# Low parts of queries and keys through a second TensorE pass in PSUM, two joined far maxima, and byte masks written in place

**Trace summary.** How to read it: one execution, slowest core, us unless ns; L and a number is a source line. 1 busy time by engine, 2 the same in 40 slices (tenths; PEclk the granted TensorE clock), 3 DMA queues, 4 the chain that set the end, 5 groups by cost and what they waited for, 6 DMA issues and landing times. The chain is left out here.

```text
span 3161.5 us, 47416 instructions
## 1 busy us (share of the span) xinstructions
PE 2900.5 (92%) x11698; PEld 1738.2 (55%) x11698; DVE 2745.8 (87%) x5564; ACT 2166.6 (69%) x4246; POOL 684.0 (22%) x1160
## 2 busy tenths in 40 slices
PE   4599999999999999999999999999999998499998
PEld 4355555555555555555555555555555554255554
DVE  5499999999999999999999999999999999166666
ACT  2377777877777777777777777777777777233332
POOL 0022222222222222222212222222222222133332
PEclk8699999999999999999999999999999999799999
DMA  3322222222222222222222222222222220245442
GB/s 127 98 61 52 53 52 52 53 66 53 53 53 53 53 53 53 66 54 53 53 53 53 53 53 66 52 48 52 51 52 53 53 47 7 55 106 107 105 109 61
DMA packets 183268, 193.22 MB, mean 61 GB/s; under 512 B 20696, under 2 KB 123232, under 8 KB 181984
## 3 DMA queue, kind: packets, MB, share of 16 engines
q1 hardware_dynamic: 181472, 186.12, 24.9%
q0 software_dynamic: 1536, 4.20, 0.3%
HBM read 63.89 MB, written 25.69 MB: 28 GB/s over the span
## 5 line engine op out<-in xcount | busy, mean ns | idle before, releaser
L373 PE MATMUL n_pO<-n_pr,n_va 128*65 128x512 f32 x2048 | 1056.8, 598 | 28.4 <-ACT n_oraw L457 18.3
L451 ACT ACTIVATE n_pr<-n_pT 128x512 f32<-128x512 f32 x1024 | 614.0, 600 | 321.1 <-PE n_pT L359 256.1
L336 PE MATMUL n_pS<-n_ks,n_qs 128*128 128x512 f32 x2048 | 602.0, 416 | 96.0 <-DVE n_fmax L497 59.7
L466 POOL TENSOR_TENSOR n_wX<-n_T,n_C 128x184 f32<-128x184 f32 x512 | 280.9, 549 | 1845.3 <-DVE n_T L504 1411.7
L355 PE MATMUL n_pT<-n_qs,n_ks 128*128 128x512 f32 x1024 | 514.3, 583 | 0.0
L336 PEld LDWEIGHTS n_pS<-n_ks,n_qs 128*128 128x128 f32 x2048 | 359.5, 191 | 192.9 <-issue 137.4
L364 PEld LDWEIGHTS n_pT<-ident,n_zs 128*128 128x128 f32 x2048 | 249.3, 141 | 352.8 <-issue 352.1
L521 DVE COPY_PREDICATED n_X<-n_low_bits,n_X 128x720 f32<-128x720 uint8 (+2 forms) x384 | 416.5, 1085 | 18.8 <-issue 1.0
L373 PEld LDWEIGHTS n_pO<-n_pr,n_va 128*65 128x65 f32 x2048 | 265.0, 137 | 220.5 <-issue 93.0
L521 DVE COPY_PREDICATED n_X<-n_high_bits,n_X 128x608 f32<-128x608 uint8 (+2 forms) x384 | 369.9, 963 | 14.4 <-ACT n_X L411 12.7
L494 DVE TENSOR_REDUCE n_fmax<-n_pS 128x1 f32<-128x512 f32 x512 | 346.6, 677 | 12.1 <-PE n_pS L336 12.0
(11 more groups left out here) (133 smaller groups left out, 3754.1 us busy)
## 6 DMA issues: line engine op xcount, KB each, us to landing
n_ks<-n_hi SPq DMA_DIRECT2D x256, 128.0 KB, 2.4
n_ks<-n_lo SPq DMA_DIRECT2D x256, 128.0 KB, 2.4
n_qs<-n_hi SPq DMA_DIRECT2D x128, 128.0 KB, 2.3
n_qs<-n_lo SPq DMA_DIRECT2D x128, 128.0 KB, 2.4
attnT_scratch<-n_oraw SPq DMA_DIRECT2D x128, 128.0 KB
aT<-attnT_scratch SPq DMA_DIRECT2D x32, 512.0 KB, 4.6
rc<-recip_scratch SPq DMA_DIRECT2D x64, 256.0 KB, 9.1
n_wd<-in_L_attn_Wkv_dram SPq DMA_DIRECT2D x64, 128.0 KB, 2.4
```

What stands on the lines that cost most here:

```text
L336: last = pe.matmul(m.pS[(s * NB + t) % 2][:, half * 512:half * 512 + 512], m.qs[pp][h][:, part * IW + t * 128:part * IW + (t + 1) * 128], ...
L373: pe.matmul(m.pO[0:DH + 1, 0:IW], m.va[pp][:, c, h, :], m.pr[c % RING][:, 0:IW], start=(c == 0), stop=(c == CHUNKS - 1)).then_inc(pv_done, 1)
L451: act.activation(m.pr[c % RING][:, 0:IW], m.pT[c % 2][:, 0:IW], ACT.Exp).then_inc(exp_done, 1)
L466: gp.tensor_tensor(wX[:, t, 0:W], T[:, t, :], C[:, t, 0:W], ALU.subtract).then_inc(w_made, 1)
```

**Starting point.**

- time, median of 3 runs: 3154.23 us (3152.92 to 3157.54)
- profiled execution, its own time: 3163.17 us
- span of the profiled execution: 3161.5 us
- busy over the span: PE, DVE, ACT, POOL: 92%, 87%, 69%, 22%
- busy in 1040 to 1580 us, inside the attention: PE, DVE, ACT, POOL: 514.62, 508.97, 419.63, 112.16 of 540 us
- granted TensorE clock in that stretch: 1.00 of full speed

**Reference program.**

```python
q, k, v = to_heads(h @ Wq), ...              # h: normalised x, N = 1024 tokens
sim = einsum('bid,bjd->bij', q, k) * d ** -0.5
G = sigmoid(sim)
P = minimum(reverse_cumsum(G), 63)           # position of each key
E = einsum('bnc,ct->bnt', q, pos_emb)        # table of 64 positions for each query
w = P - floor(P)
sim = sim + w * E[ceil(P)] + (1 - w) * E[floor(P)]
out = softmax(sim) @ v
```

**Change tried.**

- The DVE function `dve_low`, which formed `lo = raw - hi` from two SBUF copies, is gone. In its place `pe_remainder` adds a matmul of minus the identity (for queries minus eight times the identity, since `hi` is scaled by an eighth) with `hi` onto the projection that is still in `pM`, and `act_remainder` copies the bank to `lo`. The `raw` copy is now made for queries only.
- `dve_top` takes one maximum over all 840 far columns for tiles 0 and 1 of a unit; tiles 2 and 3 keep their two maxima. The joined one waits for both the scores and the copy of the near columns by ACT.
- The mask of the low bits is written over `T3` itself, and the buffer `low_bits` is gone.
- In ACT's slot `act_shift` of tiles 0 and 1 moves from the start of a slot to the end of the one before, and `project(1)` moves from behind `exp(5)` to ahead of `scores(1)`.

```diff
     def place_parts(sp, n, pp, i):
...
-        sp.wait_ge(lo_set, 4 * n + LOWS[i] + 1)
+        sp.wait_ge(proj_set, PJ * n + i + 1)
...
+    def pe_remainder(pe, n, i):
+
+        what, half = USES[i]
+        pe.wait_ge(hi_set, 4 * n + SPLITS[i] + 1)
+        pe.matmul(m.pM[:, :], m.minus["qk".index(what)][:, :], m.hi[half][:, :], start=False, stop=True,
+                  skip_group_check=True).then_inc(lo_mm, 1)
+
...
     def act_bytes(act, g):
 
         act.wait_ge(T_ready, g + 1)
-        ge(act, bits_ready, 2 * g)
+        ge(act, moved, 6 * g)
...
-            act.activation(m.raw[half][:, :], m.pM[:, :], ACT.Copy, scale=scale)
-            last = act.activation(m.hi[half][:, :], m.pM[:, :], ACT.Copy, scale=scale)
+            if what == "q":
+                act.activation(m.raw[half][:, :], m.pM[:, :], ACT.Copy, scale=scale)
+            act.activation(m.hi[half][:, :], m.pM[:, :], ACT.Copy, scale=scale).then_inc(hi_set, 1)
+            return
...
+    def act_remainder(act, n, i):
+
+        what, half = USES[i]
+        act.wait_ge(lo_mm, 4 * n + SPLITS[i] + 1)
+        act.activation(m.lo[half][:, :], m.pM[:, :], ACT.Copy,
+                       scale=DH ** -0.5 if what == "q" else 1.0).then_inc(proj_set, 1)
...
     def dve_top(dve, g, s, t, halves=(0, 1)):
 
         sl = m.pS[(s * NB + t) % 2]
+        if halves == (0, 1):
+            dve.wait_ge(S_ready, g * NB + t + 1)
+            dve.wait_ge(S_read, g * NB + t + 1)
+            dve.reduce_max(m.fmax[s % 2][:, t:t + 1], sl[:, 0:FAR], AX, negate=True).then_inc(S_max, 1)
+            return
...
-        for part, bits in ((m.high_bits, 0x201008), (m.low_bits, 0x040201)):
+        for part, bits in ((m.high_bits, 0x201008), (m.T3, 0x040201)):
             dve.tensor_scalar(part[:, :], m.T3[:, :], bits, None, ALU.bitwise_and).then_inc(bits_ready, 1)
...
-    def dve_low(dve, n, i):
-
-        half = USES[i][1]
-        dve.wait_ge(proj_set, PJ * n + i + 1)
-        dve.tensor_tensor(m.lo[half][:, :], m.raw[half][:, :], m.hi[half][:, :].bitcast(FP32), ALU.subtract).then_inc(lo_set, 1)
...
     PROJECT_AT = (0, 2, 6)
+    SPLIT_AT = (1, 4)
...
@@ PE, slot: behind pe_project, ahead of pe_scores @@
+                if c in SPLIT_AT and pj and SPLIT_AT.index(c) < len(pj[2]) and pj[2][SPLIT_AT.index(c)] in SPLITS:
+                    pe_remainder(pe, pj[0], pj[2][SPLIT_AT.index(c)])
...
@@ ACT, slot @@
             exp(2)
-            if back:
-                act_shift(act, *back, (0, 1))
             project(0)
             exp(3)
+            remainder(0)
             if back:
                 act_shift(act, *back, (2, 3))
             scores(0)
             exp(4)
             if mid:
                 act_round(act, mid[0])
+            project(1)
             scores(1)
             if mid:
                 act_bytes(act, mid[0])
             exp(5)
-            project(1)
+            remainder(1)
             if mid:
                 act_table(act, *mid)
...
             scores(3)
+            if after:
+                act_shift(act, *after, (0, 1))
             exp(8)
...
@@ DVE, slot @@
             top(0)
             top(1)
-            low(0)
             if mid:
                 dve_bits(dve, mid[0])
-            low(1)
             move(5)
```

More of the change, by code:

```diff
@@ L236, in near_attention @@
     loaded, tokens = [sem("loaded_even"), sem("loaded_odd")], sem("tokens")
-    proj_mm, proj_set, lo_set = sem("proj_mm"), sem("proj_set"), sem("lo_set")
+    proj_mm, proj_set, hi_set, lo_mm = sem("proj_mm"), sem("proj_set"), sem("hi_set"), sem("lo_mm")
     placed = [sem("placed_first"), sem("placed_second")]
@@ L243, in near_attention @@
     SHARE = {1: range(0, 1), 2: range(1, 4), 3: range(4, 6), 0: range(6, 8)}
-    LOWS = {0: 0, 1: 1, 4: 2, 5: 3}
+    SPLITS = {0: 0, 1: 1, 4: 2, 5: 3}
     LD = 3 * 16
@@ L257, in near_attention @@
     masks = {bit: part[:, :].bitcast(U8).rearrange("p (t w b) -> p t w b", w=W, b=4)[:, :, :, byte]
-             for part, bits in ((m.high_bits, (3, 4, 5)), (m.low_bits, (0, 1, 2))) for byte, bit in enumerate(bits)}
+             for part, bits in ((m.high_bits, (3, 4, 5)), (m.T3, (0, 1, 2))) for byte, bit in enumerate(bits)}
     def place(s):
@@ L284, in place_parts @@
             ge(sp, logits_ready, UP * CHUNKS * (n - 1))
-        sp.wait_ge(lo_set, 4 * n + LOWS[i] + 1)
+            apart(sp, spare)
+        sp.wait_ge(proj_set, PJ * n + i + 1)
         for h in range(2):
@@ L630, in _ @@
             pe_project(pe, 0, 0, i, 0, 1, 0)
+            if i in SPLITS:
+                pe_remainder(pe, 0, i)
         def turn_of(it, s):
@@ L658, in _ @@
             act_project(act, 0, 0, i)
+            if i in SPLITS:
+                act_remainder(act, 0, i)
         def slot(it, s, g):
@@ L666, in project, with remainder @@
                     act_project(act, pj[0], pj[1], pj[2][k])
+            def remainder(k):
+                if pj and k < len(pj[2]) and pj[2][k] in SPLITS:
+                    act_remainder(act, pj[0], pj[2][k])
             def exp(c):
@@ L721, in _ @@
     def _(dve):
-        for i in LOWS:
-            dve_low(dve, 0, i)
         def slot(it, s, g):
[L726 to L730, removed]
+            front, mid = unit(it, s, g, 0), unit(it, s, g, 1)
             def top(t, *halves):
@@ L777, in _ @@
         load_pair(sp, 1, 1)
-        for i in LOWS:
+        for i in SPLITS:
             place_parts(sp, 0, 0, i)
@@ L818, in __init__ @@
         self.steps = sb("steps", [128, 2 * PTS])
+        self.minus = two("minus", [128, 128], F32R)
         self.identR, self.onesR = sb("identR", [128, 128], F32R), sb("onesR", [128, 128], F32R)
@@ L824, in __init__ @@
         self.T, self.T3 = sb("T", [128, 4 * W]), sb("T3", [128, 4 * W], I32)
-        self.high_bits, self.low_bits = sb("high_bits", [128, 4 * W], I32), sb("low_bits", [128, 4 * W], I32)
+        self.high_bits = sb("high_bits", [128, 4 * W], I32)
         self.zs = [sb(f"zs{i}", [128, 4 * 512]) for i in range(4)]
@@ L899, in _ @@
                 link(dve.memset(last(t), -1000.0))
+            for t in m.fmax:
+                link(dve.memset(t[:, 4:6], -LOWEST))
             link(dve.memset(last(m.wX), 2.0 ** 100))
@@ L902, in _ @@
             link(dve.tensor_copy(m.identR[:, :], consts["ident"][:, :]))
+            for t, factor in zip(m.minus, (-float(DH) ** 0.5, -1.0)):
+                link(dve.tensor_scalar(t[:, :], consts["ident"][:, :], factor, None, ALU.mult))
             link(dve.tensor_scalar(m.onesR[:, :], consts["ident"][:, :], 0.0, 1.0, ALU.mult, ALU.add))
```

**Forecast.** DVE was taken to set the pace, with PE nearly full. With PE at about 19.7 us a unit afterwards and DVE at 19.0, halfway meant 0.55 to 0.6 us a unit, about 74 us: 3080 us, range 3030 to 3140.

**After the run.** New time over old: 0.9977, so close to no change.

The changed kernel took 3150.86 us (median of 15 runs, 3148.76 to 3153.55), the one before 3157.76 us beside it (15 runs). The ratio is 0.9977, with a 95% interval from 0.9969 to 0.9985: 5 to 10 us. The profiled executions differ a little more, 3149.4 us of span against 3161.5.

The account below looks back on a forecast made before the run.

Parts of the forecast that it names:

- DVE sets the pace before the change: Attention stage: DVE, busy 508.97 of 540 us, sets the pace with hardly any idle time; PE waits for its maxima.
- A unit of DVE shrinks by 1.0 us: DVE in attention: one subtraction of 0.726 us gone and 0.28 us from joined maxima, 129 us over 128 units.
- The 0.28 us of the joined maxima: DVE's far maxima: joining two couples of 512 and 328 columns saves 0.28 us a unit, from some 0.14 us fixed each.
- forecast to cost the same as before: DVE's masks, now written in place, were to cost no more and no less than before.
- TensorE's wait for the shift grows by about 0.3 us in three of four slots: PE's transposes wait longer for ACT's shift of tiles 2 and 3, behind its new copy: about 0.3 us.
- 0.29 us for the pass: PE: one added matmul of 512 columns per unit at 0.29 us, part of a growth of about 0.55 us.
- TensorE gets back 0.6 to 0.8 us a unit that it waited for the DVE maximum, and its wait for placed keys: PE in attention: both waits vanish, 0.6 to 0.8 us a unit for the maximum, 11.8 us in 1000 for keys.
- TensorE as the new limit at 19.7 us a unit, DVE at 19.0, hence halfway: Attention units of about 20 us: PE comes to about 19.7, DVE to 19.0; halfway gains 0.55 to 0.6 us a unit.
- priced as ScalarE time, of which there was enough: ACT loses 64 raw copies and gains 128 copies; it has room, busy 420 of 540 us.

**Why the prediction was wrong.**

Forecast were 3080 us, with 3140 us as the upper bound; measured were 3150.86. The direction was right, the size ten times too large (about 74 us forecast, about 7 measured). A slot, below, is the time from one unit of DVE's work to the next; four slots handle a pair of heads, with queries, keys and values projected in different ones.

- **The main cause.** In the changed kernel TensorE, with its waits for ScalarE, set the time, and it needed as long as DVE had needed before: four slots took 79.70 us before and 79.79 after (medians). DVE did get faster, three of four slots fell by 0.44 to 0.60 us, but between 1000 and 2000 us TensorE waited for a DVE maximum only 0.7 us in all, so what DVE gained was of no use to it. In the fourth slot, in which keys are projected, a second limit stood almost as high: DVE now waits 1.57 us before its first predicated copy, for the table of positions that ScalarE writes, because ScalarE first waits for the second of TensorE's new passes (keys minus their rounded part) and copies its result; that slot went from 20.48 to 22.11 us. With only the table put ahead of that copy four slots still took 79.77 us (10 us gained in all); with only a quarter of TensorE's score matmuls left out they took 79.02, as the slot of the keys still waited for the table (21 us gained); with both they took 77.97, and the kernel 3094.72 us (62 us gained).
- **DVE sets the pace before the change.** Held. With a quarter of TensorE's score matmuls left out the kernel before took 0.9988 of its time. But TensorE and ScalarE came close behind: with the subtraction cut to 2 columns and nothing added, 0.66 us between starts shrank to 0.14, some 67 us over 128 units, and only about 35 came out.
- **A unit of DVE shrinks by 1.0 us.** Mis-sized. The subtraction took 0.66 us from start to start, not its recorded 0.726. The 0.28 us of the joined maxima were worth nothing: put alone into the kernel before they gave a ratio of 1.0008, since the end of the next DVE instruction hung on GpSimd. In the changed kernel that next instruction is the first byte mask, which was forecast to cost the same as before; it took 681 ns on average against 547.
- **TensorE's wait for the shift grows by about 0.3 us in three of four slots.** Held: from 0.22 to 0.47 us in two slots of the traces. (The terms of the forecast, 0.29 us for the pass and three quarters of 0.3, make 0.52 us a unit and not 0.55, which matters little.) With the table put ahead of the second copy and ScalarE's copies of the low parts cut to 2 columns some 30 us came out, so this wait was a dear part of what was added.
- **TensorE gets back 0.6 to 0.8 us a unit that it waited for the DVE maximum, and its wait for placed keys.** Both waits went, but the first was sized from one slot (0.62 us). Between 1000 and 2000 us, some 50 units, it was 12.6 us before and 0.7 after, which is 0.24 us a unit; that for keys went from 11.8 us to none, again 0.24 us a unit.
- **TensorE as the new limit at 19.7 us a unit, DVE at 19.0, hence halfway.** This step failed. Two engines that wait for each other did not meet halfway here: the slower chain set the time. By the forecast's own numbers that was 19.7 us, a gain of some 0.3 us a unit or 40 us (and halfway from there to 19.0 is a gain of 0.65 us, not of 0.55 to 0.6). As less was given back to TensorE than forecast, even that was not reached: with ScalarE's table put ahead of its second copy, and no wait of TensorE for a DVE maximum left between 1000 and 2000 us, four units took 79.77 us, 19.94 each, and against the 79.70 us before nothing was left. What the changed kernel gained all the same shows in the means (80.24 us before, 79.86 after): the long slots, in which TensorE had waited for placed keys, are gone.
- **Not seen at all: where ScalarE's second copy of a low part stands.** It was priced as ScalarE time, of which there was enough. It cost DVE 1.57 us in one slot of four, by standing ahead of the table and waiting for TensorE.

The Trainium skill, "Perfetto Trace Analysis", section "Identifying the Most-Contended Engine", says that matmul busy time is not a good measure of how close TensorE is to its roofline. In this case it did not tell whether TensorE set the pace either: in the kernel before TensorE was busy 514.62 of 540 us, and to take a quarter of its score matmuls away left the time as it was.

Open: what the two moves inside ScalarE's slot (the shift of tiles 0 and 1 to the end of a slot, the second projected piece ahead of the scores of tile 1) do by themselves was not tried, nor what TensorE's new passes cost without the copies behind them, nor what still holds the slot of the keys at 20.05 us with both limits eased, beyond the wait for rounded positions that its trace shows.

**What to carry to other kernels.**

Where two engines are both near full, price a change on each chain over a whole period and take the larger one, not a mean. An instruction moved to an engine with spare time costs where it stands in that engine's order: ask who waits for the instruction behind it, and what it waits for itself. When one relief shows little, look whether the lost time has turned up in the next slots; then ease both limits at once before giving the idea up.

**What the runs showed that was not expected.**

- DVE's two-input subtraction was recorded longer, not later, when it met GpSimd: over the trace it took 680 ns where no GpSimd instruction ran at its start, and on average 741 ns in the kernel before and 848 ns with joined maxima where one did. Such a wait shows in no "idle before".
- In the changed kernel the first byte mask met GpSimd in this way, as the subtraction no longer stands ahead of it. Over the attention it took 727 ns in the 96 of 126 cases in which GpSimd was running at its start, and ended 0.40 us after GpSimd; in the others it took 532 ns. So the joined maxima were of no use there either: that mask ended 2.53 us after the DVE instruction on the positions, and in the kernel before, with separate maxima, 2.52 us after it in the slots without a subtraction.
